# Attention with heads of 8: the next key chunk's keys, values and first maxima made among the steps of the present one

### What is the reference?

```python
scaling = HD ** (-0.5)
q = (query @ Wq + bq).reshape(B, Sq, NH, HD).transpose(0, 2, 1, 3)
k = (key @ Wk + bk).reshape(B, Sk, NH, HD).transpose(0, 2, 1, 3)
v = (value @ Wv + bv).reshape(B, Sk, NH, HD).transpose(0, 2, 1, 3)
scores = jnp.einsum('bhqd,bhkd->bhqk', q, k) * scaling
scores = jnp.where((key_padding_mask == 0)[:, None, None, :], -jnp.inf, scores)
attn = jax.nn.softmax(scores, axis=-1)
out = jnp.einsum('bhqk,bhkd->bhqd', attn, v)
out = out.transpose(0, 2, 1, 3).reshape(B, Sq, H)
return out @ Wo + bo
```

### What was edited?

Keys, values and the maxima of group 0 of the next chunk become units of the present chunk's steps; the last four steps of a chunk (with its last weighted sums) move to the front of the next turn. Only the first chunk has an opening, shorter by one K and one V unit. The loop's last turn makes units and four steps for a chunk beyond the list, whose results aren't used; the unrolled form leaves them out. The bias rows leave the matmuls: ScalarE and VectorE add the bias as they split; only the mask row stays, as a matmul in F32R. The first query matmuls no longer wait for the set-up of the other engines.

```diff
-    opening = [("K", 0), ("K", 1), ("V", 0), ("V", 1), ("K", 2), ("K", 3)] + maxima[0] + maxima[1][:3]
-    opening += [("T", 0, 0), ("T", 0, 1)]
...
+    def units_of(i):
+
+        out = []
+        n, k = divmod(i, 16)
+        group = lambda m: (m // G, m % G)
+        rest = MAXIMA[3:]
+        if k < 14:
+            out += [("M", *group(n + 1), t, r) for j, (t, r) in enumerate(rest) if j * 14 // len(rest) == k]
+        if k == 14:
+            out += [("M", *group(n + 2), t, r) for t, r in MAXIMA[:3]]
+        if k == 15:
+            out += [("T", *group(n + 1), h) for h in range(2)]
+        if k in (11, 3):
+            m, h = (n, 0) if k == 11 else (n - 1, 1)
+            out += [("O", *group(m), h)]
+        out += {4: [("K", 0, 3)], 20: [("K", 1, 0)], 36: [("K", 1, 1)], 52: [("K", 1, 2)], 62: [("V", 1, 0)],
+                1: [("V", 0, 1)]}.get(i, [])
+        return out
+
+    MAXIMA = [(t, r) for t in range(NTOK) for r in range(R)]
+    opening = [("K", 0, 0), ("K", 0, 1), ("V", 0, 0), ("K", 0, 2)] + [("M", 0, 0, t, r) for t, r in MAXIMA]
+    opening += [("M", 0, 1, t, r) for t, r in MAXIMA[:3]] + [("T", 0, 0, h) for h in range(2)]
+    first_steps = [(i, 0) for i in range(TAIL)]
+    turn_steps = [(i, 0) for i in range(TAIL, NS)] + [(i, 1) for i in range(TAIL)]
...
         def run(eng, body):
 
+            body(Turn(0, opening=True), opening, first_steps, first_units)
             if count:
-                with eng.Fori(0, count(eng)) as a:
-                    body(lambda per, c: a * per + c, keys, keys)
...
+                total = count(eng)
+                with eng.Fori(0, total) as a:
+                    body(Turn(a), [], turn_steps, turn_units)
+                return total
+            for a in range(chunks):
+                body(Turn(a), [], turn_steps, [in_use(a, units) for units in turn_units])
+            return chunks
...
-            pe.wait_ge(S["set_up"], 2)
...
-                    pe.matmul(ring[:, l % RING, :], w_q[:, n, :], q_src[:, cols(h)], start=True, stop=False)
-                    pe.matmul(ring[:, l % RING, :], w_rows[0:1, 0, n, :], extra[0:1, :], start=False, stop=True)\
+                    pe.matmul(ring[:, l % RING, :], w_q[:, n, :], q_src[:, cols(h)], start=True, stop=True)\
                       .then_inc(S["ring_ps"], 1)
+            pe.wait_ge(S["set_up"], 2)
...
-                        pe.matmul(to, w_k[:, n, :], kT[:], start=True, stop=False)
-                        last = pe.matmul(to, w_rows[:, 1, n, :], extra[:], start=False, stop=True)
...
+                        last = pe.matmul(to, w_k[:, n, :], source(k_src, at_, later), start=True, stop=not count)
+                        if count:
+                            last = pe.matmul(to, w_mask[:], extra[:], start=False, stop=True)
...
+            def upper(k, which, n, slot):
+
+                act.activation(hi[:, k % 2, :], ring[:, slot, :], ACT.Identity, bias=bias[:, which, 1, n:n + 1],
+                               scale=split[:, which:which + 1]).then_inc(S["hi_done"], 1)
...
-                        ins = dve.scalar_tensor_tensor(out=k_s[:, n, :], in0=hi[:, n % 2, :], scalar=split[:, 1:2],
-                                                       in1=got, op0=ALU.mult, op1=ALU.add)
+                        dve.wait_ge(S["hi_done"], at_.count(G, N0 + G * later + n + 1))
+                        ins = dve.scalar_tensor_tensor(out=k_s[:, n, :], in0=got, scalar=bias[:, 1, 0, n:n + 1],
+                                                       in1=hi[:, n % 2, :], op0=ALU.add, op1=ALU.subtract)
```

More of the change, by code:

```diff
@@ L399, in small_attention_stage @@
     SCALE = SMALL_DIM ** -0.5
+    TAIL = 4
     cols = lambda h: slice(h * BANK, (h + 1) * BANK)
     rows = lambda r: slice(r * W, (r + 1) * W)
-    maxima = [[("M", n, t, r) for t in range(NTOK) for r in range(R)] for n in range(G)]
-    opening = [("K", 0), ("K", 1), ("V", 0), ("V", 1), ("K", 2), ("K", 3)] + maxima[0] + maxima[1][:3]
-    opening += [("T", 0, 0), ("T", 0, 1)]
[L407 to L420, removed]
+    def units_of(i):
[15 more added lines that the diff above has]
+        return out
@@ new lines, in small_attention_stage, with in_use @@
+    MAXIMA = [(t, r) for t in range(NTOK) for r in range(R)]
[3 more added lines that the diff above has]
+    turn_steps = [(i, 0) for i in range(TAIL, NS)] + [(i, 1) for i in range(TAIL)]
+    chunks = None if count else T // BANK
+    def in_use(a, units):
+        return [u for u in units if u[1] >= 0 and (chunks is None or a is None or a + u[1] < chunks)]
@@ L421, in small_attention_stage, with placed @@
+    def placed(i, off):
+        return [(kind, later + off, *arg) for kind, later, *arg in units_of(i)]
+    first_units = [in_use(0, placed(i, 0)) for i, _ in first_steps]
+    turn_units = [placed(i, off) for i, off in turn_steps]
+    N0 = 2 * G
+    start = [u for u in opening] + [u for units in first_units for u in units]
+    N1 = N0 + len(start)
+    place_first = {u: n for n, u in enumerate(start)}
+    order = [u for units in turn_units for u in units]
     place = {u: n for n, u in enumerate(order)}
-    NU, N0 = len(order), 2 * G
+    NU = len(order)
@@ L423, in small_attention_stage, with __init__, has, count @@
     assert NU % RING == 0
+    exact = {}
+    if chunks:
+        exact = {u: N0 + n for n, u in enumerate(start)}
+        for a in range(chunks):
+            for units in turn_units:
+                for kind, later, *arg in in_use(a, units):
+                    exact[(kind, a + later, *arg)] = len(exact) + N0
+    class Turn:
+        def __init__(self, a, opening=False):
+            self.a, self.opening = a, opening
+        def has(self, off):
+            return chunks is None or self.a + off < chunks
+        def count(self, per, c):
+            return self.a * per + c
+        def slot(self, u):
+            if self.opening:
+                return (N0 + place_first[u]) % RING
+            if chunks:
+                return exact[(u[0], self.a + u[1], *u[2:])] % RING
+            return (N1 + place[u]) % RING
+        def seen(self, u, before=0):
+            if self.opening:
+                return N0 + place_first[u] + 1 - before
+            if chunks:
+                return exact[(u[0], self.a + u[1], *u[2:])] + 1 - before
+            if u in place:
+                return self.count(NU, N1 + place[u] + 1 - before)
+            later = (u[0], u[1] + 1, *u[2:])
+            c = N1 - NU + place[later] + 1
+            return self.count(NU, max(c, N0 + place_first[u] + 1 if u in place_first else c) - before)
@@ L468, in run, with source @@
         def run(eng, body):
+            body(Turn(0, opening=True), opening, first_steps, first_units)
             if count:
-                with eng.Fori(0, count(eng)) as a:
-                    body(lambda per, c: a * per + c, keys, keys)
[L473 to L477, removed]
+                total = count(eng)
+                with eng.Fori(0, total) as a:
+                    body(Turn(a), [], turn_steps, turn_units)
+                return total
+            for a in range(chunks):
+                body(Turn(a), [], turn_steps, [in_use(a, units) for units in turn_units])
+            return chunks
+        def source(src, at_, later):
+            return keys[:] if count else src[:, cols(at_.a + later)]
+        N_LOADED = 16 * (9 if count else 8)
+        O_BASE = 4
         @block.sync
         def _(sp):
-            for to, part in ((w_q, "wq"), (w_k, "wk"), (w_v, "wv"), (w_o, "wo"), (w_rows, "rows"), (bias_v, "bv"),
+            for to, part in ((w_q, "wq"), (w_k, "wk"), (w_v, "wv"), (w_o, "wo"), (bias, "bias"), (bias_v, "bv"),
                              (bias_o, "bo")):
@@ L500, in _, with body, unit @@
                         pe.wait_ge(S["ring_free"], l - RING + 1)
-                    pe.matmul(ring[:, l % RING, :], w_q[:, n, :], q_src[:, cols(h)], start=True, stop=False)
-                    pe.matmul(ring[:, l % RING, :], w_rows[0:1, 0, n, :], extra[0:1, :], start=False, stop=True)\
+                    pe.matmul(ring[:, l % RING, :], w_q[:, n, :], q_src[:, cols(h)], start=True, stop=True)\
                       .then_inc(S["ring_ps"], 1)
[L505 to L510, removed]
-                    if kind == "K":
[L512 to L515, removed]
-                        pe.matmul(to, w_k[:, n, :], kT[:], start=True, stop=False)
-                        last = pe.matmul(to, w_rows[:, 1, n, :], extra[:], start=False, stop=True)
+            pe.wait_ge(S["set_up"], 2)
+            def body(at_, ahead, steps, units):
+                def unit(u):
+                    kind, later, n, *arg = u
+                    to = ring[:, at_.slot(u), :]
+                    pe.wait_ge(S["ring_free"], at_.seen(u, RING))
+                    if kind == "K":
+                        if count:
+                            if at_.opening and n == 0:
+                                pe.wait_ge(S["mask_set"], 1)
```

(119 more changed lines are left out.)

95 lines of the change are left out of this document (46 added, 49 removed).

### What does the profiler show before the change?

The page is one execution under the profiler, slowest core; times in us unless marked ns, Lnnn a source line. Parts: engine busy times, 40 slices in busy tenths (PEclk is TensorE's granted clock), DMA queues, the critical chain, the costliest instruction groups (busy, mean ns, idle before and its releaser), DMA issues. The chain is left out here.

```text
span 4782.5 us, 68907 instructions
## 1 busy us (share of the span) xinstructions
PE 4329.2 (91%) x21823; PEld 2153.7 (45%) x21823; DVE 2806.1 (59%) x3447; ACT 2436.3 (51%) x4388; POOL 2820.9 (59%) x1598
## 2 busy tenths in 40 slices
PE   6988879989898998799699999999999999999973
PEld 2333345545454555233445445454444545445431
DVE  3656576868686685556655555555555555555405
ACT  1344555657565564155355555555555555555530
POOL 0000075758576573000198888888888897888880
PEclk8678889999999999588799999999999999999985
DMA  0000000000000000000100000000000000000000
GB/s 19 3 3 0 0 37 23 3 25 12 14 15 12 19 6 4 9 1 1 33 2 2 3 3 1 4 1 3 3 3 2 1 4 2 3 3 1 1 0 10
DMA packets 17985, 34.62 MB, mean 7 GB/s; under 512 B 3418, under 2 KB 12250, under 8 KB 16746
## 3 DMA queue, kind: packets, MB, share of 16 engines
q1 hardware_dynamic: 17642, 30.22, 2.0%
HBM read 29.69 MB, written 0.52 MB: 6 GB/s over the span
## 5 line engine op out<-in xcount | busy, mean ns | idle before, releaser
L1190 POOL TENSOR_TENSOR xat_p_sum<-xat_p_sum,xat_p_full 128x1024 f32<-128x1024 f32 x768 | 1833.6, 2387 | 230.4 <-ACT xat_p_full L1140 194.4
L1231 DVE TENSOR_REDUCE xat_part<-xat_ring 128x2 f32<-128x1024 f32 (+1 forms) x815 | 934.0, 1182 | 549.9 <-PE xat_ring L1009 547.1
L1140 ACT ACTIVATE xat_p_full<-xat_sc 128x512 f32<-128x512 f32 (+1 forms) x1632 | 870.1, 593 | 727.4 <-PE xat_sc L1049 691.4
L1035 PE MATMUL xat_acc<-xat_p_full,xat_v 128*64 128x512 f32 (+1 forms) x3264 | 792.0, 605 | 0.0
L1048 PE MATMUL xat_sc<-xat_q_hh,xat_k_hl 128*128 128x512 f32 (+1 forms) x1632 | 777.3, 476 | 15.1 <-ACT xat_p_full L1140 13.7
L1049 PE MATMUL xat_sc<-xat_q_lm,xat_k_h 128*128 128x512 f32 (+1 forms) x1632 | 645.7, 396 | 0.0
L1048 PEld LDWEIGHTS xat_sc<-xat_q_hh,xat_k_hl 128*128 128x128 f32 (+1 forms) x1632 | 303.5, 186 | 302.1 <-issue 155.6
L1882 POOL TENSOR_TENSOR loc_weights_n<-loc_probs,loc_rinv 128x512 f32<-128x512 f32 (+1 forms) x384 | 326.1, 870 | 169.4 <-DVE loc_rinv L2012 169.3
L1866 POOL TENSOR_TENSOR loc_sind<-loc_qk,loc_tab 128x512 f32<-128x512 f32 x192 | 239.8, 1272 | 229.9 <-DVE loc_squares L1935 168.6
L1035 PEld LDWEIGHTS xat_acc<-xat_p_full,xat_v 128*64 128x64 f32 (+1 forms) x3264 | 197.0, 136 | 368.7 <-issue 290.0
L1532 PE MATMUL loc_pr<-loc_w_qkv,loc_xs 128*128 128x512 f32 x576 | 296.8, 640 | 55.9 <-DVE loc_cosd L1929 42.9
(11 more groups left out here) (418 smaller groups left out, 6851.4 us busy)
## 6 DMA issues: line engine op xcount, KB each, us to landing
loc_w_qkv<-in_L_ffn_w SPq DMA_DIRECT2D x6, 1536.0 KB, 7.4
loc_w_o<-in_L_ffn_wo SPq DMA_DIRECT2D x6, 512.0 KB, 3.5
xat_ctxT<-in_ctxT SPq DMA_DIRECT2D x12, 256.0 KB, 2.7
xat_w_qk<-in_L_xattn_wqk SPq DMA_DIRECT2D x16, 128.0 KB, 2.0
loc_w<-in_L_ffn_w SPq DMA_DIRECT2D x6, 341.0 KB, 3.0
loc_w<-in_L_ffn_w SPq DMA_DIRECT2D x6, 192.0 KB, 2.3
loc_rope<-in_rope SPq DMA_DIRECT2D x1, 1024.0 KB
xat_w_o<-in_L_xattn_wo SPq DMA_DIRECT2D x16, 64.0 KB, 1.8
```

The source lines that it names most:

```text
L1035: last = pe.matmul(acc[h * GROUP:(h + 1) * GROUP, :], v[0:size, t, e * GROUP:(e + 1) * GROUP], p_full[0:size, (e * NT + t) % RING, cols(h) ...
L1140: act.activation(p_full[0:size, at_.buffer(t), cols(h)], sc[0:size, n % 3, :], ACT.Exp, scale=GROUP ** -0.5).then_inc(S["exp_done"], 1)
L1190: pool.tensor_tensor(p_sum[:, e, :], first_in, p_full[:, at_.buffer(t), :], ALU.add)\
L1231: ins = dve.tensor_reduce(part[:, 2 * t:2 * t + 2, c], slot[:, :, 0:chunks[c][1]], AX.X, ALU.max)
```

### How long did it take before?

| what | before |
|---|---|
| median of three runs (lowest to highest) | 4798.25 us (4797.1 to 4805.53) |
| profiled execution, first to last instruction | 4782.5 us |
| TensorE busy | 4329.2 us (91%) |
| GpSimd busy | 2820.9 us (59%) |
| VectorE busy | 2806.1 us (59%) |
| ScalarE busy | 2436.3 us (51%) |
| mean granted TensorE clock | 0.926 |

### Faster or slower?

Faster: a run takes 2.3% less time than it did.

The kernel after takes 4681.56 us (median of four runs, 4675.92 to 4689.53), the kernel before beside it 4797.68 us: ratio 0.9766, 95% interval 0.9743 to 0.9789, 116 us less. On another occasion the same two kernels gave 4661.86 and 4783.02 us, ratio 0.9730 (0.9710 to 0.9751). A ratio here is estimated from the single runs and isn't the quotient of the two medians: 0.9766 stands for 112 us, 0.9730 for 129 us, where the medians differ by 116 and 121 us. The forecast of 4681 us was met, but two of its parts were not, as the experiments show.

The account below looks back on a forecast made before the run. VectorE's maxima and TensorE share the limit in groups 0 to 2, ScalarE bounds the fourth; 139 + 18 + 33 + 16 - 30 - 40 - 13 - 6 = 117 us, 4798 - 117 = 4681 us, range 4645 to 4725.

Parts of the forecast that it names:

- Openings gone: Between chunks: two openings removed in the first attention, one in the second, 2 x 46.9 + 44.8 = 139 us saved.
- The fourth group and the key and value units: Chunk steps: four fourth groups take 26.5 instead of 19.0 us, 30 us lost; key and value units 10 us a turn, 40 us.
- The rival case: Key and value units stall three engines' queues, 24 units costing 120 us, clock falls later too: about 4825 us; slower 0.03.
- The surplus of the loop's last turn: First attention's last turn, for a nonexistent chunk: four surplus steps 6 us, beside its share of maxima and unit costs.
- Slow first groups gone: First groups after removed openings: they no longer run partly at the lower clock, about 18 us saved.
- the loop's gaps: Loop of the first attention: its own gap on VectorE, 4.31 us, stays; 13 us charged.
- Bias matmuls: Both attentions: eight query units each lose a 2.07 us matmul, 33 us; first openings lose further bias matmuls, about 16 us.
- Nothing for the rest of the kernel: Stages between the attentions: the forecast's sum holds no term for them.

### Why the total was right and two of its parts were not

**The main cause.** The time fell by 116 us between the medians (ratio 0.9766; 0.9730 when repeated) for two reasons of a similar size. Taking the bias rows out of the query and key matmuls, alone on the kernel before, gave 63 us by the ratio (0.9868; 56 us between the medians, 59 us in the trace of the two attentions); 45 us of it lie in the query units, 34.4 and 32.9 us before and 12.5 and 10.2 us without the bias rows. Doing the next chunk's keys, values and first maxima among the steps gave the rest: 51 us more in that trace, 761.9 to 710.6 us (703.1 us when repeated), and 0.010 to 0.014 of ratio. Three interior openings of 45 to 47 us left the path, and nearly two thirds of that was given back. The overlap with the bias rows kept was not run, so how far the two halves depend on each other is open.

**Openings gone, 139 us: right.** No opening stands between chunks after the change. From one chunk's first factors (a short exponential of ScalarE in each group, used as a mark) to the next chunk's, a turn of the masked attention went from 153.2 and 150.0 us to 126.7 and 126.0 us, one of the self-attention from 147.3 to 123.2 us.

**The fourth group and the key and value units: right.** A fourth group of 19.0 us was to become a full one, 26.5 us, and key and value units were to cost 10 us a turn. In the self-attention four groups in a row with them took 112.2 us, and its group with maxima alone 25.9 us: 112.2 - 4 x 25.9 = 8.6 us a turn. A key unit added 1.4 us to a group (27.9 for 26.5). The rival case, in which every such unit stalls all three engines for 5 us and the later groups lose the clock too, is far from that; the middle groups ran at the full clock, the masked attention's fourth ones at 0.89 to 0.94.

**The surplus of the loop's last turn: right.** The last turn makes maxima, key and value units and four steps for a chunk that doesn't exist; 7.5, 10 and 6 us were forecast. Leaving them out of a kernel with the loop written out took the last chunk from 120.5 to 98.8 us: 21.7 us.

**Slow first groups gone, 18 us, with 13 us for the loop's gaps: wrong for the masked attention, and in the self-attention right in half of the traces.** This step failed. It took the opening as the reason for the lower clock in the first group of a chunk. With the opening gone, the masked attention's groups took 38.3 and 39.3 us at a clock of 0.69 and 0.57 (33.8 and 33.7 us at 0.80 when repeated), instead of 26.5 us; before they had taken 32.8 and 29.9 us. The loop's back edge now lies inside them, where VectorE stands for 3.43 us. With the loop written out as three turns the same groups took 28.7 and 27.2 us at 0.94 and 1.00. In all traces together, eight such groups with a back edge took 33.7 to 39.3 us and four with the loop written out 27.0 to 28.8 us, so the loop is shown as a cause. That the gap itself brings the clock down is likely but not shown: in seven of the eight groups the clock fell 1.4 to 3.1 us after the gap, in one 3.6 us before it. Nor is the loop the only cause: the self-attention has none, and its second chunk's first group took 27.7 to 28.3 us in three traces and 36.2 to 36.3 us in three others.

The loop as a whole cost 32 us of the masked attention's steps in one trace of the kernel and 16 us in the other (26 and 9 us by the ratios of the whole time), where 13 us were charged; without the first group of the first chunk, which varied by 9 us with the loop and without it, 32 and 25 us. Not all of that is the clock: at 1.00 a middle group took 27.9 us in the loop and 27.3 us written out. That writing out also turns waits against a counted register into waits on constants wasn't tried apart.

**Bias matmuls, 33 us of query units and 16 us in the first openings: the first term too small.** The 33 us were sixteen matmuls of 2.07 us at the lower clock. The query stretches in fact fell from 34.4 to 12.3 and from 32.9 to 9.7 us, 45 us, because the remaining eight matmuls of each also ran faster: the granted clock, 0.50 throughout before, rose to the upper level inside the stretch (0.78 and 0.75 on average). Putting a one-row matmul of zeros back into each query unit brought back 34.6 and 33.2 us at 0.50. The first openings became 9.3 and 11.0 us shorter, 20 us for 16, but the first groups behind them 3.5 and 5.0 us longer (35.6 to 39.1 and 33.7 to 38.7 us). With the bias rows gone and all openings kept, the five openings became 31.5 us shorter and the groups of steps 17 us longer together.

**Nothing for the rest of the kernel.** The forecast let the stages between the attentions stay as they were. Their code did, but they took 13 us more in the trace (1368.2 to 1381.3 us); why is open.

So 49 us were forecast for the bias part, and 56 to 63 us measured; 68 us for the overlap, and 51 us measured in the trace of the attentions, 49 to 66 us by the ratios. By whole times alone neither error is clear of the noise (the bias part's interval is 48 to 79 us); the traces show them, in the query units and in the first groups. The two errors have opposite signs, and the total came out at 4682 us for a forecast of 4681 us. The agreement is partly luck.

### What carries over to other kernels?

Pipelining across the turns of a loop moves the back edge out of a pause and into the work: look for its gap on the engine that the others wait for (here 3.43 us on VectorE), and price what the groups around it lose in clock as well as the gap (here 25 to 32 us for the whole loop, where 13 us were charged). When the last turn prepares a chunk that doesn't exist, that preparation is on the path unless something hides it. And when a diff does two things, time each alone: here the part that the change's title doesn't mention was worth as much as the part that it does.

### What did the hardware show that was not expected?

In these traces TensorE stayed at 1.2 GHz although it was busy nearly all of the time. In each of the two attentions eight pairs of matmuls of equal length and columns ran at 0.50 for 33 to 35 us when the second of each pair was one row deep, in the kernel before (32.10 of 34.4 us busy) and with zeros put back alike; with 128 rows the clock rose within some 6 us and the same pairs took 17.0 and 16.8 us. The Trainium skill says of this clock ("TensorE: Matmul & The Clock Gate", section "What's actually happening") that "the default state is throttled, and activity releases the throttle". The traces agree that it begins throttled and, with 128 rows, is released (1.92 us a matmul, then 1.02 us); with one row it was not released before the stretch ended (2.07 us a matmul throughout).

The first group of a chunk, which runs partly at either clock, changed by up to 9 us between traces of one kernel (39.1 and 29.8 us in the masked attention's first chunk; 27.7 and 36.3 us in the self-attention's second). What decides it is open.
